# Query and key projections from two fp16 parts of normalised rows and weights, in five passes of up to 128 rows

**Profiler page.** The page is one execution under the profiler, slowest core; times in us unless marked ns, Lnnn a source line. Parts: engine busy times, 40 slices in busy tenths (PEclk is TensorE's granted clock), DMA queues, the critical chain, the costliest instruction groups (busy, mean ns, idle before and its releaser), DMA issues.

```text
span 905.3 us, 19400 instructions
## 1 busy us (share of the span) xinstructions
PE 777.5 (86%) x5654; PEld 483.2 (53%) x5654; DVE 677.6 (75%) x1460; ACT 439.1 (49%) x811; POOL 414.8 (46%) x467
## 2 busy tenths in 40 slices
PE   5999879579999977678688736999999999999994
PEld 5864324235567721111377734666666666666662
DVE  4677677853367768688466678999899999999993
ACT  1333355543323376776633523555555555555552
POOL 7499988860022387787700304750023333333332
PEclk9999996559989989889699558999999999999997
DMA  9644444420010033344450891131232222222221
GB/s 270 237 144 135 129 125 131 137 90 0 3 61 1 2 123 115 118 132 125 122 236 1 346 373 42 66 75 40 91 72 36 36 36 36 38 40 36 37 31 14
DMA packets 64400, 87.88 MB, mean 97 GB/s; under 512 B 12672, under 2 KB 50624, under 8 KB 63184
## 3 DMA queue, kind: packets, MB, share of 16 engines
q1 hardware_dynamic: 53744, 69.66, 24.4%
q0 software_dynamic: 9424, 14.73, 7.9%
q10 hardware_dynamic: 1168, 2.58, 1.1%
HBM read 53.64 MB, written 33.31 MB: 96 GB/s over the span
## 4 chain that ended last, share of the span: by engine, by line
PE 71%; DVE 16%; ACT 5%; issue 4%; DMA 2%; DVEq 0%; ACTq 0%; POOL 0%; POOLq 0%
PE psum L1168 22%; PE psum L1187 10%; PE psum L916 10%; PE psum L1177 4%; DVE arena_b L531 2%; PE psum L496 2%; PE psum L507 2%; PE psum L1112 2%; PE psum L886 2%; PE psum L1009 2%; PE psum L483 2%; PE psum L394 2%; PE psum L1021 1%; PE psum L1056 1%; DVE arena L331 1%
## 5 line engine op out<-in xcount | busy, mean ns | idle before, releaser
L1168 PE MATMUL psum<-arena,xT 128*128 (+1 forms) x915 | 229.5, 382 | 1.0 <-ACT xT L1416 0.6
L871 POOL DMA_INDIRECT out<-orow,dest x43 | 77.2, 1795 | 162.7 <-DVE orow L1845 149.2
L1831 DVE SCALAR_TENSOR_TENSOR arena_b<-arena_b 128x256 f16<-128x256 f32 x366 | 138.8, 421 | 13.8
L1423 ACT ACTIVATE arena_b<-psum 128x256 f32<-128x256 f32 x183 | 70.2, 383 | 157.9 <-PE psum L1168 157.9
L1168 PEld LDWEIGHTS psum<-arena,xT 128*128 128x128 f16 x915 | 87.0, 98 | 67.6 <-issue 2.4
L1187 PE MATMUL psum<-arena,hidT 128*128 (+1 forms) x1098 | 121.1, 247 | 0.8 <-DVE orow L1845 0.5
L1428 ACT ACTIVATE hidT<-psum 128x512 f16<-128x512 f16 x183 | 109.1, 596 | 9.2 <-PE psum L1177 9.2
L916 PE MATMUL psum<-arena 97*128 97x384 f32 (+1 forms) x288 | 100.0, 503 | 1.2 <-DVE arena_b L1597 1.2
L797 POOL TENSOR_TENSOR hidT<-stage,scale 128x512 f16<-128x512 f32 (+1 forms) x81 | 80.7, 996 | 43.2 <-DMA stage<-in_w 38.6
L801 POOL TENSOR_TENSOR stage<-stage,hidT 128x512 f16<-128x512 f32 (+1 forms) x81 | 91.3, 1127 | 6.4
L1187 PEld LDWEIGHTS psum<-arena,hidT 128*128 128x128 f16 x1098 | 88.7, 98 | 1.5 <-issue 1.2
(11 more groups left out here) (225 smaller groups left out, 1175.9 us busy)
## 6 DMA issues: line engine op xcount, KB each, us to landing
stage<-in_w SPq DMA_DIRECT2D x54, 256.0 KB, 2.9
arena<-parts SPq DMA_DIRECT2D x8, 1536.0 KB, 13.4
arena<-in_patches SPq DMA_DIRECT2D x18, 384.0 KB, 8.0
parts<-hidT SPq DMA_DIRECT2D x54, 128.0 KB, 2.5
parts<-stage SPq DMA_DIRECT2D x54, 128.0 KB, 2.5
stage<-in_w SPq DMA_DIRECT2D x27, 192.0 KB, 2.4
arena<-parts SPq DMA_DIRECT2D x8, 576.0 KB, 32.8
xrow<-slots SPq DMA_DIRECT2D x43, 96.0 KB, 2.0
```

Source lines behind the costliest of these rows:

```text
L871: pool.indirect_dma_start(out[:, :], bass.IndirectOffsetOnAxis(dest[:, m, 0:1], 0), orow[:, m % 2, :], None, compute_op=ALU.add).then_inc( ...
L1168: mm = pe.matmul(bank[u][:, :], xT16[:, b, k, :], w13_all[:, ds(e * 2 * W13 + w * W13 + h * 2 * HIDDEN + u * 512, 512)], start=(k, h, w) = ...
L1831: dve.scalar_tensor_tensor(out=dst, in0=sgate[:, u, :], scalar=SILU_LIMIT, in1=sup[:, u, :], op0=ALU.min, op1=ALU.mult).then_inc(hid_parts, 1)
```

**Timings so far.**

- median of 3 runs: 911.44 us (908.39 to 914.29)
- the profiled execution's own time: 907.12 us
- its span in the trace: 905.3 us
- TensorE, matmuls: 777.5 us busy (86%)
- VectorE: 677.6 us busy (75%)
- ScalarE: 439.1 us busy (49%)
- GpSimd: 414.8 us busy (46%)
- mean granted clock of TensorE: 0.908 of full speed
- chain that ended last, by engine: TensorE 71%, VectorE 16%, ScalarE 5%, issue 4%, DMA 2%

**Computes.**

```python
h = _L0_tok_ref(x, W_proj, b_proj)            # patches @ W_proj.T + b_proj
y = _layernorm(h, axis=-1)
q = heads(y @ Wq); k = heads(y @ Wk); v = heads(y @ Wv)
fmap = lambda t: jax.nn.elu(t) + 1.0
q = fmap(q); k = fmap(k)
kc, vc = (k, v)
for i in range(STAGES):                       # 3: keys are pooled and mapped, values pooled
    ...
    kc = kc.reshape(b, H, -1, 2, D).mean(axis=3)
    kc = _mlp(kc, pool_W[i], pool_b[i], pool_g[i], pool_be[i])
    vc = vc.reshape(b, H, -1, 2, D).mean(axis=3)
...
out = out / (q_k_sum + 1e-06)
...
```

**Modification.** Normalised rows and the query and key weights are each split into an fp16 value and an fp16 rest. The 192 features are divided into a top of 128 and a low part of 64 instead of two halves of 96. Slot 0 of `x16` holds the value of the top, slot 2 its rest, slot 1 the value and the rest of the low part in one slot of 128 rows, slot 3 the value of the low part and a row of ones. Five fp16 passes (up to 128 rows) per pair take the place of two fp32 ones. VectorE normalises each tile in two operations (the low part is stored twice), ScalarE copies the values in two, and VectorE subtracts the rests in two. After tile 12, ScalarE and VectorE split the two weight matrices, scaled by 16. The projections come out 16 times their size; Exp and the minimum carry the factor, and a map of the first pooling takes it out. Sums for the pooled values go over three slots instead of two, and their projection takes three fp32 passes of 128 rows instead of two of 96.

```diff
+TOP, LOW = 128, DIM - 128
+X_PARTS = 3
+PROJECTION = ((0, 0, 128), (2, 0, 128), (0, 2, 128), (1, 1, 128), (3, 3, LOW + 1))
...
-        x1T = view(arena, o, [2, TOKENS]); o += 2 * TOKENS
+        x16 = arena[:, o:o + 2 * TOKENS].bitcast(F16).rearrange("p (k t) -> p k t", k=4); o += 2 * TOKENS
...
             def turn_x1(it, b):
                 t = it * 2 + b
-                pe.wait_ge(x1_ready, t + 1)
-                pe.wait_ge(x1T_ready, t + 1)
+                pe.wait_ge(x1_ready, 2 * t + 2)
+                pe.wait_ge(x1T_ready, 2 * t + 2)
                 for h in range(2):
-                    mm = pe.transpose(bank[2 + b][0:HALF, h * TILE:(h + 1) * TILE],
-                                      xrow[:, b, h * HALF:(h + 1) * HALF], ident[:, :])
+                    mm = pe.transpose(bank[2 + b][:, h * TILE:(h + 1) * TILE], x1row[:, b, h * TOP:(h + 1) * TOP],
+                                      ident[:, :])
                 mm.then_inc(x1T_ps, 1)
...
             def project(w, ps_sem, at, t):
                 c, j = divmod(t, COUPLES)
                 for a in range(2):
-                    for h in range(2):
-                        rows = HALF + 1 if h == 0 else HALF
-                        p = 2 * j + a
-                        mm = pe.matmul(bank[at + a][:, 0:CHUNK], w[0:rows, h, p * 128:(p + 1) * 128],
-                                       x1T[0:rows, h, c * CHUNK:(c + 1) * CHUNK], start=(h == 0), stop=(h == 1))
+                    p = 2 * j + a
+                    for x, part, rows in PROJECTION:
+                        mm = pe.matmul(bank[at + a][:, 0:CHUNK], w[0:rows, part, p * 128:(p + 1) * 128],
+                                       x16[0:rows, x, c * CHUNK:(c + 1) * CHUNK], start=(x, part) == (0, 0), stop=(x == 3))
                 mm.then_inc(ps_sem, 1)
...
-                    mm = pe.matmul(bank[7][:, F_CHUNK[1]:F_CHUNK[1] + K3], wv[0:HALF, h, p * 128:(p + 1) * 128],
-                                   xpf[0:HALF, h, :], start=(h == 0), stop=(h == 1))
+                for x, half in ((0, 0), (2, 0), (1, 1)):
+                    mm = pe.matmul(bank[7][:, F_CHUNK[1]:F_CHUNK[1] + K3], wv[:, half, p * 128:(p + 1) * 128],
+                                   xpf[:, x, :], start=(x == 0), stop=(x == 1))
                 mm.then_inc(v_ps, 1)
...
-            act.dma_start(wv[0:HALF], dram["wv"]).then_inc(wqkv_in, 16)
-            act.dma_start(wk[0:HALF], dram["wk"]).then_inc(wqkv_in, 16)
-            act.dma_start(wq[0:HALF], dram["wq"]).then_inc(wqkv_in, 16)
+            act.dma_start(wk_in, dram["wk"]).then_inc(wqkv_in, 16)
+            act.dma_start(wq_in, dram["wq"]).then_inc(wqkv_in, 16)
+            act.dma_start(wv, dram["wv"]).then_inc(wqkv_in, 16)
...
-            with act.Fori(0, TILES // 2) as it:
+            def tokens_high(it):
                 for b in range(2):
                     t = it * 2 + b
                     norm1(t, b)
                     act.wait_ge(x1T_ps, t + 1)
-                    act.activation(x1T[0:HALF, :, ds(t * TILE, TILE)],
-                                   bank[2 + b][0:HALF, 0:2 * TILE].rearrange("p (h t) -> p h t", h=2),
-                                   ACT.Copy).then_inc(x1T_ready, 1)
+                    act.activation(x16[:, 0:2, ds(t * TILE, TILE)],
+                                   bank[2 + b][:, 0:2 * TILE].rearrange("p (h t) -> p h t", h=2),
+                                   ACT.Copy).then_inc(x1_high, 1)
+                    act.activation(x16[0:LOW, 3, ds(t * TILE, TILE)], bank[2 + b][0:LOW, TILE:2 * TILE],
+                                   ACT.Copy).then_inc(x1_high, 1)
+            with act.Fori(0, WEIGHTS_AT) as it:
+                tokens_high(it)
+            act.wait_ge(wqkv_in, 48)
+            for src, dst in ((wk_in, wk), (wq_in, wq)):
+                act.activation(dst[:, 0:2, :], src, ACT.Copy, scale=SCALE).then_inc(w_high, 1)
+            with act.Fori(WEIGHTS_AT, TILES // 2) as it:
+                tokens_high(it)
             def exp_couple(S, used, at, t):
                 act.wait_ge(S[0], t + 1)
...
-                act.activation(kg[:, t % 2, :, :], psum[:, at:at + 2, 0:CHUNK], ACT.Exp, bias=minus1[:, :]).then_inc(S[1], 1)
+                act.activation(kg[:, t % 2, :, :], psum[:, at:at + 2, 0:CHUNK], ACT.Exp, bias=log_scale_minus1[:, :],
+                               scale=1.0 / SCALE).then_inc(S[1], 1)
...
+            dve.memset(x16[LOW:LOW + 1, 3, :], 1.0).then_inc(ones_set, 1)
...
-            with dve.Fori(0, TILES // 2) as it:
+            def tokens_low(t, b):
+                dve.wait_ge(x1_high, 2 * t + 2)
+                at = bank[2 + b]
+                dve.tensor_tensor(x16[:, 2, ds(t * TILE, TILE)], at[:, 0:TILE], x16[:, 0, ds(t * TILE, TILE)],
+                                  ALU.subtract).then_inc(x1T_ready, 1)
+                dve.tensor_tensor(x16[LOW:2 * LOW, 1, ds(t * TILE, TILE)], at[LOW:2 * LOW, TILE:2 * TILE],
+                                  x16[LOW:2 * LOW, 1, ds(t * TILE, TILE)], ALU.subtract).then_inc(x1T_ready, 1)
+            def normalise(it, first=False):
...
+                    if b or not first:
+                        tokens_low(t - 1, 1 - b)
                     dve.wait_ge(ln1_act, t * 2 + 2)
                     dve.wait_ge(ln1_stat, t + 1)
-                    dve.tensor_scalar(xrow[:, b, :], hrow[:, b, :], mv1[:, b, 0:1], rs1[:, b:b + 1],
-                                      ALU.subtract, ALU.mult).then_inc(x1_ready, 1)
+                    for to, first, n in ((0, 0, DIM), (DIM, TOP, LOW)):
+                        dve.tensor_scalar(x1row[:, b, to:to + n], hrow[:, b, first:first + n], mv1[:, b, 0:1],
+                                          rs1[:, b:b + 1], ALU.subtract, ALU.mult).then_inc(x1_ready, 1)
+            normalise(0, True)
+            with dve.Fori(1, WEIGHTS_AT) as it:
+                normalise(it)
+            for i, (src, dst) in enumerate(((wk_in, wk), (wq_in, wq))):
+                dve.wait_ge(w_high, i + 1)
+                dve.scalar_tensor_tensor(out=dst[:, 2:4, :], in0=src, scalar=SCALE, in1=dst[:, 0:2, :], op0=ALU.mult,
+                                         op1=ALU.subtract).then_inc(ones_set, 1)
+                dve.wait_ge(ones_set, 2 * i + 2)
+                dve.memset(dst[LOW:LOW + 1, 3, :], SCALE).then_inc(ones_set, 1)
+            with dve.Fori(WEIGHTS_AT, TILES // 2) as it:
+                normalise(it)
+            tokens_low(TILES - 1, 1)
...
-                dve.scalar_tensor_tensor(out=dst, in0=kg[:, t % 2, :, :], scalar=1.0, in1=psum[:, at:at + 2, 0:CHUNK],
+                dve.scalar_tensor_tensor(out=dst, in0=kg[:, t % 2, :, :], scalar=SCALE, in1=psum[:, at:at + 2, 0:CHUNK],
...
-            xv = x1T[0:HALF].rearrange("p h (i t) -> p h i t", t=TOKENS_PER_IMAGE)
+            xv = x16.rearrange("p h (i t) -> p h i t", t=TOKENS_PER_IMAGE)
             def pooled_rows(h):
                 images = slice(h * IMAGES, (h + 1) * IMAGES)
-                dve.tensor_reduce(xp[0:HALF, images, 0:4], xv[:, h, :, 0:32].rearrange("p i (r t) -> p i r t", t=8),
+                dve.tensor_reduce(xp[:, images, 0:4], xv[:, h, :, 0:32].rearrange("p i (r t) -> p i r t", t=8),
                                   AX.X, ALU.add).then_inc(xp_out, 1)
-                dve.tensor_reduce(xp[0:HALF, images, 4:5], xv[:, h, :, 32:36].unsqueeze(2), AX.X,
+                dve.tensor_reduce(xp[:, images, 4:5], xv[:, h, :, 32:36].unsqueeze(2), AX.X,
...
-                    dve.tensor_scalar(wbd[:, 0:STAGES, :], wbd[:, 0:STAGES, :], 0.5, None, ALU.mult).then_inc(prep, 1)
+                    dve.tensor_scalar(wbd[:, 1:STAGES, :], wbd[:, 1:STAGES, :], 0.5, None, ALU.mult).then_inc(prep, 1)
+                    dve.tensor_scalar(wbd[:, 0, :], wbd[:, 0, :], 0.5 / SCALE, None, ALU.mult).then_inc(prep, 1)
...
-                if t in (7, 10):
-                    dve.wait_ge(x1T_ready, TILES + 2)
-                    pooled_rows(t // 3 - 2)
+                if t in (7, 9, 11):
+                    dve.wait_ge(x1T_ready, 2 * TILES + 4)
+                    pooled_rows(t // 2 - 3)
...
+    def top_low(w):
+        return np.stack([w[:TOP], np.concatenate([w[TOP:], w[TOP:]])], 1)
```

More of the change, by code:

```diff
@@ L96, in build @@
         w2_all = arena[:, w13_cols:w13_cols + EXPERTS * W2].bitcast(F16)
-        PREP, SMALL_LOADS, N_CONST = 7, 5, 59
+        PREP, SMALL_LOADS, N_CONST = 8, 5, 59
         def view(base, start, shape):
@@ L114, in build, with parts16 @@
         o = PAIRS * TOKENS
-        x1T = view(arena, o, [2, TOKENS]); o += 2 * TOKENS
+        x16 = arena[:, o:o + 2 * TOKENS].bitcast(F16).rearrange("p (k t) -> p k t", k=4); o += 2 * TOKENS
         wo = view(arena, PAIRS * TOKENS, [PAIRS, DIM])
-        wq = view(arena, o, [2, HEADS * HEAD_DIM]); o += 2 * HEADS * HEAD_DIM
-        wk = view(arena, o, [2, HEADS * HEAD_DIM])
+        def parts16(start):
+            return arena[:, start:start + 2 * HEADS * HEAD_DIM].bitcast(F16).rearrange("p (k n) -> p k n", k=4)
```

(64 more changed lines are left out.)

**Forecast.** The prediction took TensorE to bound the query projection before, and VectorE to limit the keys after. Its terms, -15 - 9 + 4 + 5 + 7 = -8 us, gave 903 us, range 890 to 916.

**Outcome.** Change in run time: -1.0%.

| | before | after |
|---|---|---|
| median of 3 runs | 911.44 us (908.39 to 914.29) | 902.43 us (900.75 to 902.80) |
| the profiled execution's own time | 907.12 us | 902.8 us |
| its span in the trace | 905.3 us | 901.0 us |
| TensorE, matmuls | 777.5 us (86%) | 742.3 us (82%) |
| VectorE | 677.6 us (75%) | 702.1 us (78%) |

The ratio is 0.9898, with an interval (95%) from 0.9855 to 0.994: about 1% faster. The two profiled executions lie 4.3 us apart, less than the medians (9.0 us); the traced execution of the kernel before was quicker than all three that make its median.

What follows compares the result with a forecast made beforehand.

Steps and rivals of the forecast that it cites:

- size of an fp16 pass: Query projection: 384 columns take about 163 ns, so the ten passes of a couple of head pairs take 1.63 us.
- the embedding loop: Loop with a 2.44 us period: 5 us more for a second normalising operation, about 7 us for splitting the weight matrices.
- faster: Whole kernel: the outcome that it gets faster, given a chance of 0.45.
- same: Whole kernel: the outcome that its time counts as unchanged, given a chance of 0.41.
- The queries: Query projection: no longer bound by TensorE, two couples in flight take 3.7 us, 18 couples about 34 us; gain 15 us.
- The keys: Key projection: TensorE drops 20 us, but VectorE takes over as the limit, so a gain of 9 us.
- second normalising operation: Embedding loop: lengthens the circle of VectorE and ScalarE by some 0.3 us in each of 18 tiles, 5 us.
- split of the weights: Embedding loop: splitting the two weight matrices stops it once, about 7 us with the fills.
- The pooled values: Six pooled-value products: three fp32 passes for two, about 4 us more.

**Why the prediction was right, and which term of it was not.**

The kernel became about 1% faster, 911.44 to 902.43 us, where 903 was forecast. The direction, the cause and the size of an fp16 pass were right; that the number came so close is partly luck. Two errors of nearly the same size cancelled: the embedding loop lost 10.7 us more than forecast, and the stretch between keys and queries came out 8.4 us better. What is left does not give 8 us either. In the traces before and after, the embedding loop lost 22.7 us, and the keys, the stretch between and the queries gained 6.9, 6.4 and 11.3: 1.9 us in all where 8 were forecast, and 3.9 us against a second trace of the kernel before. The rest of the 9.0 us between the medians lies where the change does nothing: what follows the queries took 652.2 to 661.2 us in the eight traces of these kernels and their variants. Of the chances the largest, 0.45, stood on "faster"; with 2% as the bar, 1.0% is "same", which had 0.41.

**The main cause of the outcome.** Five fp16 passes take less of TensorE than two fp32 ones, and this is worth some 16 us to the end of the kernel; what the change adds around them takes back half of that or more. With the fp32 passes put back into the new kernel, and all else as it is, it took 918.42 us, 16.0 more than the new kernel's 902.43 us (the two did not run side by side; their ratios to the kernel before lie 2.2% apart, which is some 20 us). In the traces the difference is 16.2 us at the end of the queries and 16.3 us at the end of the span, of which 10.9 us arise in the queries and 4.5 us in the keys. That kernel without fp16 passes is 1.0114 times the kernel before (1.0044 to 1.0183; medians 918.42 and 908.21 us), so the rest of the change by itself costs some 10 us: 22.7 us more in the embedding loop, less what the stretch between keys and queries gained.

**The queries: forecast -15, measured about -13.** The step said that the projection would no longer be bound by TensorE, but by the circle of projection, Exp and finish with two couples in flight, 3.7 us for two. The trace has 1.82, 0.91 and 0.97 us in turn, 3.79 us for two steps. From the first to the last finishing operation the queries went from 44.3 to 33.0 us, and the time from the start of the first projection, at 1.2 GHz, to the first finishing operation from 6.1 to 4.1 us (these 2.0 us lie in the stretch between keys and queries, as that is counted here). The size of a pass was right too: forecast were 1.63 us for the ten passes of a step, and two Exps released by successive projections begin 1.63 us apart, against 2.75 us for the eight fp32 records of before:

```profile
213.01 0.90 ACT L1303 ACTIVATE arena_b<-psum,log_scale_minus 128x768 f32<-128x768 f32 x1 [1.81 <-PE psum L927]
214.64 0.90 ACT L1303 ACTIVATE arena_b<-psum,log_scale_minus 128x768 f32<-128x768 f32 x1 [0.73 <-PE psum L927]
```

**The keys: forecast -9, measured -5 to -7.** The step said that VectorE would take over as the limit there. It did: TensorE's busy share in this stretch fell from 92% to 72%, VectorE's rose from 69% to 80%, VectorE's share of the chain through it from about a quarter to over half, and 17.8 us less of TensorE's work made it 6.9 us shorter. Over all traces it took 64.2 to 65.8 us in the kernel before and 58.2 to 60.3 us with fp16 passes; with the fp32 passes put back 62.7.

**The embedding loop: forecast +12 (5 for the second normalising operation, 7 for the split of the weights), measured +22.7.** This is the term that was mis-sized. The step counted VectorE's operations at the length that they have alone and left out GpSimd, which splits expert weights between SBUF tiles from 32.5 us on. With GpSimd held back until the loop had ended, the loop took 56.0 us, 13.6 more than the 42.4 before: that is the 12 of the forecast and a little more (a period of 2.68 us, and 7.9 us for the split of the weights). With GpSimd at work the loop took 65.1 us, so 9.1 us are waiting for it. With the second normalising operation taken out instead, and GpSimd at work, the loop took 57.2 us. In the kernel before, with one such operation in a tile, GpSimd costs nothing that can be measured: with it held back there, the loop took 43.0 us, against 42.4 and 44.7 with it at work.

The mechanism stands in the durations. The normalising operations, issued while GpSimd works on SBUF, show no idle time before them; they are simply longer, and the pair ended 0.04 to 0.06 us after an operation of GpSimd in all eleven tiles. In the kernel before there was one normalising operation in a tile. It was longer three times (0.95 to 1.30 us) and mostly began just before an operation of GpSimd ended and took 0.38 us. The second one, right behind it, begins when GpSimd has just begun its next: 64 columns took 1118 ns on the mean, 309 ns with GpSimd quiet. It goes the other way too: beside the two long subtractions of the weights, operations of GpSimd on 384 columns took 2.22 and 2.30 us, and 0.83 and 0.91 us soon after. Not every operation of VectorE is caught: those that read PSUM kept their length (295 and 294 ns), and so did the statistics, which read SBUF alone (361 and 360 ns). The Trainium skill, page "SBUF — State Buffer", section "Who interferes with whom", calls the port pair that the two engines share an exclusive lock for the whole instruction, and says "Issue order, not op shape, decides who blocks"; these rows agree with it, 1118 ns against 309 for the same operation.

**The pooled values: forecast +4, measured about +5 for the pass itself, but the stretch around it got shorter.** With the third pass taken out, the stretch between keys and queries took 68.2 us, with it 73.1, so the term was right. That the stretch was nevertheless shorter than the 79.5 us before was in no step of the forecast, and it is the error that made up for the loop: without the 2.0 us of the first projection it got 4.4 us shorter where 4 us more were forecast. It is not likely to be chance: three traces of the old layout (two halves of 96 features) gave 77.2 to 79.5 us, four of the new one (128 and 64) with three passes 72.4 to 74.9, the one with fp32 projections among them. But without the first projection of the queries the two groups nearly touch, 71.1 to 73.2 and 66.1 to 70.6 us. TensorE's mean granted clock in the stretch was 0.64 to 0.72 in the old layout and 0.73 to 0.78 in the new. In the first trace of the kernel before, TensorE stayed at 1.2 GHz from about 135 to 151 us though busy, and four of the six products ran at that level, wholly or in part, in the two other traces of the old layout two; in the new one only the first product did. That the low clock is all of it isn't shown: in the trace of the old layout with GpSimd held back TensorE was busy at that level for less than 6 us at the beginning, and the stretch still took 77.2 us. What in the new layout keeps the clock up stays open; it is not the third pass, since without it all products but the first ran at the same speed, and not the fp16 passes, since with the fp32 ones put back the mean clock was 0.76.

**What to carry to other kernels.**

Price a new VectorE operation between SBUF tiles by what GpSimd does at that moment, not by its length alone: here the second of two normalising operations in a row, beside a steady stream of GpSimd operations, cost most of one GpSimd operation per turn, and the profile books it as VectorE's busy time. Two ways out were tried: giving the operation's work to another engine (7.9 us off the loop) and letting GpSimd's background work start later (9.1 us off the loop). Neither showed clearly in the total. Making the operation read PSUM was not tried; the operations that read PSUM kept their length. When fewer passes free TensorE, look for the next limit before counting the passes: with two steps in flight, a step cost half of the circle of its three engines here. And when a forecast in total comes true, add up its terms in the trace: here they came to 1.9 to 3.9 us of the 8.

**What was not expected of the hardware.**

Two VectorE operations in direct succession, 192 and 64 columns, took 0.60 us with GpSimd quiet and 1.44 us in four tiles in a row (1.38 to 2.23 us in all eleven) with GpSimd at work, the smaller one the longer on the mean. The granted clock of TensorE between the same two stages was 0.64, 0.72 and 0.71 in three traces of the old layout, 0.75, 0.78, 0.73 and 0.76 in four of the new, and 0.82 in one with a pass fewer; the spread within each layout is as large as the step between them, and the runs don't say what sets it.
